# Summing the states of a scan with four 32-column identity matmuls in place of one of 128 columns

## What was changed

`COLUMNS = 32` is new. Each matmul of the sum, 128 identity columns into 128 output partitions, becomes four: 32 identity columns (all 128 rows of them) into output partitions j to j + 31, each with the same 512 columns of `hc` as the moving operand. The accumulation flags, the waits and the one semaphore increment behind the last matmul stay.

```diff
@@ -18,6 +18,7 @@
 WRING = 6
 GROUP = 2
 HRING = 3
+COLUMNS = 32
@@ -462,8 +463,9 @@
                     pe.wait_ge(S["hc_done"], OPEN + t * N + n + 1)
                     for h in range(HALVES):
-                        last = mm(psum_y[h][:, :], ident[:, :], hc[:, (t * N + n) % HRING, h, :], start=False,
-                                  stop=n == N - 1)
+                        for j in range(0, P, COLUMNS):
+                            last = mm(psum_y[h][j:j + COLUMNS, :], ident[:, j:j + COLUMNS],
+                                      hc[:, (t * N + n) % HRING, h, :], start=False, stop=n == N - 1)
                     last.then_inc(S["sum_done"], 1)
```

## The program it belongs to

```
E, N, R, K = (256, 16, 8, 4)          # channels, states, rank, taps; L = 64*64 per batch
dA = exp(dt[..., None] * A)
dBx = dt[..., None] * Bm[:, :, None, :] * xm[..., None]
def step(h, inp):
    dA_t, dBx_t, C_t = inp
    h = dA_t * h + dBx_t
    y = einsum('ben,bn->be', h, C_t)   # the sum over the 16 states
    return (h, y)
_, ys = scan(step, h0, (dA, dBx, Cm))
y = ys + Dp[i] * xm
y = y * silu(z)
out = u + y @ W_out[i]
```

## The kernel as it stood

| | |
|---|---|
| time, median of 3 runs | 4547.84 us (4543.9 to 4618.62) |
| profiled execution, slowest core | span 4621.0 us, the cores 4540.8 to 4621.0 us |
| clock and span of die 0 and die 1 (medians) | 0.768, 4579.7 us and 0.815, 4542.8 us |
| DVE busy | 4195.5 us (91%) |
| PE busy | 3207.5 us (69%), 6337 matmul records |
| ACT busy, POOL busy | 2055.5 us (44%), 2008.3 us (43%) |

### Its profile

How to read it: one execution, slowest core, us unless ns; L and a number is a source line. 1 busy time by engine, 2 the same in 40 slices (tenths; PEclk the granted TensorE clock), 3 DMA queues, 4 the chain that set the end, 5 groups by cost and what they waited for, 6 DMA issues and landing times. The chain is left out here.

```text
span 4621.0 us, 26575 instructions; the slowest of 8 cores (4540.8 to 4621.0 us)
## 1 busy us (share of the span) xinstructions
PE 3207.5 (69%) x6337; PEld 1236.1 (27%) x6337; DVE 4195.5 (91%) x3647; ACT 2055.5 (44%) x3422; POOL 2008.3 (43%) x888
## 2 busy tenths in 40 slices
PE   4666666666666666666666777676676677679999
PEld 1222222222222222222222222232222222233332
DVE  5999999999999999999999999999699999973224
ACT  4444444544444444444444444443444444334442
POOL 1554545545545455555444554544254554440000
PEclk8778787887787878787787667676777677678877
DMA  5344434444444344333444344434344444410000
GB/s 136 91 104 95 93 91 91 99 101 92 92 95 96 91 93 107 91 91 91 92 98 101 92 92 94 96 91 95 71 119 99 93 95 95 93 41 0 0 0 9
DMA packets 83947, 393.57 MB, mean 85 GB/s; under 512 B 18488, under 2 KB 20688, under 8 KB 42192
## 3 DMA queue, kind: packets, MB, share of 16 engines
q1 hardware_dynamic: 83792, 391.89, 36.8%
HBM read 348.87 MB, written 42.99 MB: 85 GB/s over the span
## 5 line engine op out<-in xcount | busy, mean ns | idle before, releaser
L953 POOL TENSOR_TENSOR hc<-work,bc_ring 128x1024 f32<-128x1024 f32 x640 | 1626.8, 2542 | 1950.3 <-DVE work L835 1861.9
L465 PE MATMUL bank<-hc,ident 128*128 128x512 f32 x2560 | 1653.8, 786 | 801.3 <-POOL hc L953 801.2
L820 DVE TENSOR_TENSOR bank<-dtx,bc_ring 128x512 f32<-128x512 f32 x1120 | 1776.1, 1628 | 0.2
L835 DVE TENSOR_TENSOR_SCAN work<-work,kept,bank 128x512 f32<-128x512 f32 x1120 | 1364.6, 1257 | 0.0
L465 PEld LDWEIGHTS bank<-hc,ident 128*128 128x128 f32 x2560 | 565.4, 240 | 1725.4 <-POOL hc L953 1208.7
L694 ACT ACTIVATE work<-dt_s,A_s 128x512 f32<-128x512 f32 x1280 | 831.6, 709 | 183.7 <-DVE kept L843 175.2
L422 PE MATMUL bank<-un,w_cv 128*128 128x512 f32 x640 | 346.1, 679 | 135.9 <-DVE zs L797 112.3
L458 PE MATMUL bank<-xm,D_diag 128*128 128x512 f32 x160 | 146.2, 1068 | 389.8 <-DVE yg L851 389.8
L1424 DVE TENSOR_TENSOR acc<-acc,probs 128x512 f32<-128x512 f32 x120 | 82.8, 692 | 242.5 <-ACT probs L1349 242.5
L657 ACT ACTIVATE sp_q<-sp_s 128x512 f32<-128x512 f32 x80 | 49.7, 621 | 485.8 <-DVE sp_s L783 485.8
L422 PEld LDWEIGHTS bank<-un,w_cv 128*128 128x128 f32 x640 | 130.2, 210 | 331.8 <-issue 311.5
(11 more groups left out here) (193 smaller groups left out, 3280.0 us busy)
## 6 DMA issues: line engine op xcount, KB each, us to landing
bc_ring<-bc_rows_dram SPq DMA_DIRECT2D x320, 1024.0 KB, 7.5
bc_rows_dram<-xp_rows SPq DMA_DIRECT2D x40, 1024.0 KB, 9.8
X<-in_x_dram SPq DMA_DIRECT2D x5, 2048.0 KB, 17.0
work<-in_L_conv_conv_w_dram SPq DMA_DIRECT2D x2, 512.0 KB
out_dram<-X SPq DMA_DIRECT2D x4, 256.0 KB, 2.2
w_z<-in_L_conv_W_in_dram SPq DMA_DIRECT2D x2, 256.0 KB
ew<-in_L_ffn_expert_w_dram SPq DMA_DIRECT2D x1, 512.0 KB
w_out<-in_L_conv_W_out_dram SPq DMA_DIRECT2D x2, 128.0 KB
```

The costliest lines, as they stand in the source:

```text
L465: last = mm(psum_y[h][:, :], ident[:, :], hc[:, (t * N + n) % HRING, h, :], start=False, stop=n == N - 1)
L820: dve.tensor_tensor(psum_u[h][:, :], dtx[:, h, :], bc_row(g, 0), ALU.mult).then_inc(S["inputs_done"], 1)
L835: dve.tensor_tensor_scan(slot, slot, inputs_of[h][:, :], kept[:, k:k + 1] if q % NJ else zero_c, ALU.mult, ALU.add).then_inc(S["scan_done" ...
L953: TT(hc[:, g % HRING, :, :], work[:, g % WRING, :, :], bc_row(g, 1).rearrange("p (o c) -> p o c", o=1).to_broadcast([P, HALVES, CH]), ALU. ...
```

## Timing with the edit

The kernel now needs 1.8% more time.

| | before | after |
|---|---|---|
| first runs, median of 3 | 4547.84 us (4543.9 to 4618.62) | 4627.11 us (4624.34 to 4631.37) |
| ratio of the first runs | | 1.0176, 95% interval 1.0132 to 1.0219 |
| second set, on one chip, median | 4613.43 us (4543.78 to 4628.59), 11 runs | 4592.37 us (4543.08 to 4622.19), 6 runs |
| ratio of the second set | | 0.9963, 95% interval 0.9846 to 1.0079 |

The account below looks back on a forecast made before the run. The prediction took DVE to stay the bound in the stages, at 6.25 us a state and 4545 us in all; about 130 us of lag over 40 tiles made it 4680 us, range 4530 to 6300 us.

Parts of the forecast that it names:

- TensorE has slack in the stages: In the stages DVE sets the 6.25 us of a state; TensorE, busy 4.07 us before, needs 5.0 us after the change.
- The sum doubles to eight slots of 0.43 us: In the sum, a block's second record waits for its first, sharing time only with the next block's first: 3.4 us.
- 130 us of lag at the tiles' ends: Convolutions bunch at a tile's end, so TensorE lags 0 to 6 us, about 3, on each of 40 tiles, together 130 us.
- No overlap at all: Rival for the sum: 16 records one by one, 6.9 us, 8.4 with the rest, so 5950 us or more; chance a third.

## Afterwards

### Why the prediction was wrong in its step on the overlap, and why its range held

**TensorE has slack in the stages: right.** The forecast was that DVE sets the 6.25 us of a state and that TensorE fills only 4.07 us of them. DVE is busy 999.31 of 1000 us in the stages before and after, and the last record of the sum begins at 4109 us before (core 2) and 4111 us after (core 3). That the slack is real, and ends, shows on the other side: with the matmuls of 15 of 16 states sent to one block of 32 partitions TensorE became the bound (1000.00 of 1000 us busy, DVE 622.04), and cores at the full clock took 5670 us. Part of DVE's busy time is not work of its own but time behind POOL (last section), so the bound is the chain of both.

**The sum doubles to eight slots of 0.43 us: wrong, and this is the step that failed.** The forecast had records start in program order, each waiting for the record of its own block ahead, so that neighbours shared only one slot and a state took 3.4 us. The slot itself was right: weight loads stand 0.43 us apart in both kernels. But in the changed kernel all four blocks run together: 16 records take 1.92 us where the 4 wide ones took 1.98 us. Their weight loads come four at a time, one group per slot. Issuing both halves of a block before the next block, which that rule would have stretched to 5.6 us a state, left it at 1.95 us. The same 32 records took 3.64 us in four blocks and 13.92 us in one, 3.8 times as long. The Trainium skill, "TensorEngine Tiling (Array Packing)", Key Properties, has it that different tiles can load weights and multiply in parallel; the trace agrees, with four loads in 0.13 us where one takes 0.11 us. The Trainium skill, "TensorE: Matmul & The Clock Gate", Part 3, gives a measured 2.38 times for three column tiles; the 3.8 times here are for four.

**130 us of lag at the tiles' ends: wrong, it was 2 us at most.** This is what the last record of the sum, at 4111 us instead of 4109, leaves room for. The forecast lag of about 3 us a tile (which is 120 us over 40 tiles) hung on the doubled sum. TensorE's time in the sum went from 397 to 378 us in 1000 us, so no lag arose for the three slots of `hc` or the wait at a tile's start to take up; that wait is 104 us in 1000 us after and was 108 us. What lag a sum of 3.4 us would bring no run shows.

**No overlap at all, given a third: right in kind, 280 us too high.** The forecast was 16 slots, 8.4 us a state and 5950 us at the high clock. With all matmuls but those of each tile's last state in one block it was 8.0 us a state, and cores at the full clock took 5670 us. The last states, 5 us each on 40 tiles, are 200 us of the difference; TensorE's other work, 1.3 us a state at this clock for 1.58, is another part. That the median of the three runs, 5986 us, lies beside 5950 us is chance: it is the time of a pair of cores with a lowered clock.

**The measured outcome.** The change costs and gains nothing that can be measured, because its four narrow matmuls run beside each other and together take the time of the wide one (1.92 us a state for 1.98), and because TensorE had time to spare anyway. On one chip the ratio is 0.9963 (0.9846 to 1.0079), and the cores outside a late pair (those that end below 4550 us) end at 4540.1 us on average with the change and 4540.5 us without it. The first three runs read 4627.11 us against 4547.84 us. In the profiled one of them, 4624.34 us, the excess lies in the attention part, which the change does not touch: a pair of cores had a granted clock of 0.81 there, began 187 matmul records in 100 us instead of 224, and ended at 4622 us while the other six ended at 4534 to 4544 us. The profiled execution of the kernel before has the same pair at the same clock, and ends at 4621.0 us. Over all runs 14 of 20 of the kernel before and 7 of 9 of the changed one end above 4560 us.

**The number was luck.** The forecast was 4680 us, with 0.55 on slower by over 2% and 0.41 on within 2%; both sets of runs came out within 2%, to which it gave the smaller chance. The 4680 us stood 53 us from the first median by a term of 130 us that did not exist, beside some 80 us of a late pair that the sum did not have, though the cores' spans before, 4540.8 to 4621.0 us, held it. The range held because it ran from 4530 to 6300 us. What decides when a pair gets the lower clock stays open; whether four blocks at work change its chance, nine runs can't tell (above 4615 us end 6 of 9 with the change and 7 of 20 without).

### What to carry to other kernels

f32 matmuls of 32 columns (128 rows, 512 columns moving) into four different blocks of 32 output partitions cost together what one of 128 costs (1.92 us a state for 1.98), and in one block about four times that. So splitting a full matmul by columns gains nothing by itself; packing pays where narrow matmuls exist already and can be given different blocks. Look at the spans of all cores before reading a difference of two medians: where the slowest core is now an undisturbed one and now one of a late pair, compare the undisturbed cores, and the part that the change touches. A change on an engine that others keep waiting, as TensorE here, can't shorten the kernel; it can lengthen it once the engine's work fills the time it has, as with one block.

### What the runs showed of the hardware

- The granted clock of the stages, 0.80 before, is a mixture: TensorE idles 2 to 3 us between sums, and the sum after such idle time took 3.65 us (1.2 GHz, after 2.73 us idle) or 1.98 us (2.4 GHz, after 1.99 us idle). Where it never idled, with the matmuls in one block, the clock was 1.00 on six cores from 1000 to 4000 us.
- The 0.81 of the attention part is no such mixture but steady: the f32 matmul records of one line there (L1281) have a median of 702 ns on core 2 and 593 ns on core 4. The Trainium skill, "TensorE: Matmul & The Clock Gate", Seeing it yourself, tells of a peak-current limit that takes a whole die to 13/16 once three of its cores run dense matmuls. The size, 0.81, agrees with the trace. At equal times from their own starts cores 2 and 3 stood at 0.81 and cores 0 and 1 at 1.00, but that does not speak against the whole die, as no row ties the times of different cores together. In the trace of the kernel before, periods of 0.81 run from 58 to 2147 us on core 0 and from 2520 to 4608 us on core 2, some 2090 us each time. In the run with the blocks in another order, periods begin on core 7 at 57, 821, 1677, 2421 and 3280 us and on core 5 each time 855 us later. This fits one limit on the die that meets its two pairs at different places of their program. Against it, in the profiled run of the changed kernel at 4569.29 us and in that with the matmuls in one block only one pair was lowered, and the other pair of its die not at all; so the reach is not settled here.
- DVE's multiply of the inputs took 1629 ns in the changed kernel and 978 ns, the same shape, where TensorE was the bound and POOL was busy 360 of 1000 us instead of 501. The trace shows what takes the time. Two pairs of rows of the kernel before, core 2 (POOL's multiply, and DVE's two, of which the second is held):

```profile
1509.28 3.43 DVE L820 TENSOR_TENSOR bank<-dtx,bc_ring 128x512 f32<-128x512 f32 x2
...
1509.52 2.62 POOL L953 TENSOR_TENSOR hc<-work,bc_ring 128x1024 f32<-128x1024 f32 x1 [3.75 <-DVE work L835]
...
1514.98 3.41 DVE L820 TENSOR_TENSOR bank<-dtx,bc_ring 128x512 f32<-128x512 f32 x2
...
1515.20 2.64 POOL L953 TENSOR_TENSOR hc<-work,bc_ring 128x1024 f32<-128x1024 f32 x1 [3.06 <-DVE work L835]
```

DVE's rows end 0.57 and 0.55 us after POOL's. Of the 280 such multiplies between 1000 and 2000 us, 142 took 0.66 to 0.69 us and the other 138 took 1.76 to 2.85 us, and each of these ended 0.55 to 0.56 us after an instruction of POOL had ended; the 40 with no POOL instruction beside them were all short. Some 260 of DVE's 999.31 busy us are thus time behind POOL, before and after alike. The scans, 1.25 to 1.27 us each, show no such stretch.
